# A decoder layer with a mixture of experts: one-hot products for the last tokens, a new order for the last batches, and the last expert's rows by products

## The chip, the cores and the metric

One core of a Trainium2 chip runs the whole layer in one launch. The metric is device time in microseconds (us): the median of three runs, 239.16 us before the change (237.54 to 240.02). One further execution was profiled; the rows below come from it.

## What is computed

Eight batches of 128 tokens with 128 features go through causal attention (16 heads), cross-attention to 77 context rows, and a mixture of 8 experts in which each token goes to its two best. Cut to what matters:

```python
x = x + attention(layernorm(x)); x = x + cross_attention(ctx, layernorm(x))
probs, idx = top_k(softmax(layernorm(x) @ gate_w.T), 2)        # 1024 tokens, 8 experts
for k in range(2):
    pos   = cumsum(onehot(idx[:, k]))[token] - 1               # place within the expert
    valid = pos < capacity                                     # capacity 160 per expert and k
    disp[idx[:, k], pos] = x where valid                       # tokens gathered by expert
    out += weight_k * expert(disp)[idx[:, k], pos] where valid # silu(gate) * up, then down
x = x + out
```

## The kernel before

Each expert has SLOTS = 324 places (160 for each k, padded to 3 tiles of 108). The program has two phases.

**Attention phase.** Every engine walks the same steps n (one step is one group of 4 heads, 4 steps a batch), each with four places. The table `PLACE` says at which place after a batch's heads its "chain" runs: `za`, `z` (output projection), `stat2`, `tr2`, `x1T`, `sc2`, `min2`, `p2`, `trp2`, `p2T`, `o2` (cross-attention), `stat3`, `tr3`, `x2T`, `lg` (router), `choice` (top two), `pf` (a product that counts how many earlier tokens chose each expert), `xn3` (the normed rows, written to `rows`), `slots` (the slot of every token). Then GpSimd scatters the batch's rows, with weight and target row appended, to DRAM (`dispatched_rows`) by two indirect DMAs. Engines run in order: a step that waits holds up all that is written behind it. `rows` is double-buffered, so `xn3` of batch b waits for the scatter of batch b-1 and older.

**Expert phase.** When all rows are scattered, SyncE reads them back (`dsp`, one DMA an expert), TensorE transposes them (`dispatch`), ScalarE and VectorE split them into a high and a low part (`dispatch_hi`, `dispatch_lo`), and a loop over i (4 steps an expert, 32 in all) runs: TensorE gate and up products, ScalarE silu (`sg`), VectorE product (`hT`), ScalarE high part (`hT_hi`), VectorE low part (`hT_lo`), TensorE `down` three steps later. ScalarE goes sg(i), hT_hi(i), sg(i+1): sg, hT and hT_hi follow one another. `AT` places the rest: `out_by_d` (i = 4e+6), `by_row` and `weigh` (i = 4e+7). `weigh` writes `eo`, which has two buffers, so weigh(e) waits until the scatters of expert e-2 have landed. GpSimd scatters the rows of `eo` to DRAM (`pairs`), three indirect DMAs an expert. At the end `pairs` is read back to `y_sb` and added to x2 in eight VectorE adds.

**Weights.** They too are split in high and low: `split_hi` on VectorE, `split_lo` on GpSimd behind it, 24 chunks. Chunks 0 to 17 are split during attention, 18 to 20 between the phases, 21 to 23 at i = 1 to 3. GpSimd's first `pairs` scatter stands behind its last `split_lo`. 23 products without use (`WARM`) keep TensorE busy ahead of the first expert.

Of the kernel before, what the change touches and what calls it, by code (L numbers as in the profile page):

```python
# [15 lines left out]
def decoder_layer(nc, x, ctxT, q_w, k_w, v_w, w_w, wkT, wvT, bv, wq, bq, woT, bo, gate_wT,  # L16
# [49 lines left out]
    with ExitStack() as ctx:  # L66
# [41 lines left out]
        x2T = sb("x2T", [P, T])  # L108
# [13 lines left out]
        slot = sb("slot", [P, B, 2], I32)  # L122

        with ExitStack() as attention_phase:
# [26 lines left out]
            bo_bc = sb1("bo_bc", [S2, D])  # L153
            vw_hi = sb1("vw_hi", [P, H * DV], F32R)
# [9 lines left out]
            vo = sb1("vo", [S2, B, D])  # L164
# [4 lines left out]
            s2_sb = sb1("s2_sb", [P, S2])  # L169
            p2 = sb1("p2", [P, S2])  # L170
            p2T = sb1("p2T", [S2, T])
# [6 lines left out]
        dsp = sb("dsp", [P, E, NT, ROW])  # L178
# [8 lines left out]
        y_sb = sb("y_sb", [P, B, 2, D])  # L187

# [3 lines left out]
        GATE, UP, DT, OT, OUT_B = [0, 1], [2, 3], 4, [5, 7], 6  # L192

# [8 lines left out]
        w_hi_ok w_lo_ok dT_ps dT_hi_ok dT_ok g_ps u_ps sg_ok h_ok h_hi_ok h_lo_ok oT_ps oT_ok o_ps eo_ok  # L202
        zeroed sum_ok stored""".split()
# [35 lines left out]
        WARM = (8, 23)  # L239
        STEPS = range(-1, G + 3 + max(PLACE.values()) // 4)  # L240

        def chain_at(n, place, steps):

            at = 4 * n + place
            found = []
            for b in range(B):
                for k in steps:
                    if 4 * (NG * b + NG + 2) + PLACE[k] == at:
                        found.append((b, k))
            return found  # L250
# [38 lines left out]
        def split_w(part, e, k):  # L289

            return w_first[part][:, e, k, :] if e < WR else w_later[:, e - WR, part, k, :]

# [6 lines left out]
        def _(sp):  # L299
# [43 lines left out]
            for e in range(2, E):  # L343
                load_expert(e)
            sp.wait_ge(S["scattered"], 2 * B * 16)
            for e in range(E):
                sp.dma_start(dsp[0:TILE, e, :, :],
                             disp[e * SLOTS:(e + 1) * SLOTS, :].rearrange("(p t) r -> p t r", t=NT)) \
                    .then_inc(rows_in[e], 16)

            for i in range(2):
                sp.wait_ge(added[i], 16 * NT * E // 2)
# [9 lines left out]
        def _(pool):  # L362
# [28 lines left out]
            for i in range(NV):  # L391
# [14 lines left out]
                   channel_multiplier=-1, allow_small_or_imprecise_dtypes=True)  # L406
            g.memset(taken[:, :, :], 0.0)
# [18 lines left out]
            def chain(n, place):  # L426
# [4 lines left out]
                for b, k in chain_at(n, place, ("rstd2", "rstd3", "weights", "scatter")):  # L431
# [4 lines left out]
                    elif k == "weights":  # L436

                        pool.wait_ge(S["ratio_ok"], b + 1)
                        if b:
# [4 lines left out]
                                        ALU.mult).then_inc(S["wts_ok"], 1)  # L444
                    else:
# [32 lines left out]
            for e in range(E):  # L478
                for i in range(NT):
                    pool.wait_ge(S["eo_ok"], NT * e + i + 1)  # L480
                    pool.indirect_dma_start(  # L481
                        out=pairs, out_offset=bass.IndirectOffsetOnAxis(
                            ap=dsp[0:TILE, e, i, D + 1:D + 2].bitcast(I32), axis=0),
                        in_=eo[0:TILE, e % 2, i, :], in_offset=None,
                        bounds_check=2 * N - 1, oob_is_err=False).then_inc(added[e % 2], 16)

        @block.scalar
        def _(act):
# [104 lines left out]
            def dispatch_hi(e):  # L593
                act.wait_ge(S["dT_ps"], e + 1)
                if e >= 2:
                    act.wait_ge(S["u_ps"], FC * (e - 1))
                a.copy(dT_hi[:, e % 2, :], ps[:, DT, 0:SLOTS]).then_inc(S["dT_hi_ok"], 1)

            def out_by_d(e):

                act.wait_ge(S["oT_ps"], e + 1)
                if e:
                    act.wait_ge(S["o_ps"], e)
                a.copy(oT[:, :], ps[:, OT[e % 2], 0:SLOTS]).then_inc(S["oT_ok"], 1)
# [12 lines left out]
            for i in range((E + 2) * FC):  # L617
# [8 lines left out]
                if e < E:  # L626
# [6 lines left out]
            for i in range(2):  # L633
                act.wait_ge(added[i], 16 * NT * E // 2)
# [5 lines left out]
        def _(dve):  # L640
# [114 lines left out]
            def chain_step(b, k):  # L755
# [55 lines left out]
                elif k == "slots":  # L811
# [11 lines left out]
                    v.tensor_tensor(slot[:, b, :], relok[:, :], dump_row[:, b, :], ALU.add) \  # L823
# [60 lines left out]
            for i in range(CHUNKS, 3 * (E - 1)):  # L884
                split_hi(i)
            dispatch_lo(0)
            for i in range(E * FC + 1):
                if i < E * FC:
                    dve.wait_ge(S["sg_ok"], i + 1)
                    dve.wait_ge(S["u_ps"], i + 1)  # L890
                    if i >= 2:
                        dve.wait_ge(S["h_lo_ok"], i - 1)
                    v.tensor_tensor(hT[:, i % 2, :], ps[:, UP[i % 2], 0:SLOTS], sg[:, i % 2, :], ALU.mult) \  # L893
                        .then_inc(S["h_ok"], 1)
                expert_steps(2 * i, (("lo", dispatch_lo),))
                if i:
                    hidden_lo(i - 1)
                expert_steps(2 * i + 1, (("lo", dispatch_lo),))
                if 1 <= i <= 3:
                    split_hi(3 * (E - 1) + i - 1)  # L900

            for i in range(B // 2):
                dve.wait_ge(y_in[i], 16)
                two = x2[:, 2 * i:2 * i + 2, :]
# [4 lines left out]
        def _(pe):  # L909
# [19 lines left out]
            def project(u):  # L929
# [30 lines left out]
                last.then_inc(S["proj_ps"], 1)  # L960

# [72 lines left out]
            def chain(n, place):  # L1034
                for b, k in chain_at(n, place, ("za", "z", "tr2", "sc2", "trp2", "o2", "tr3", "lg", "pf")):
                    chain_step(b, k)
# [75 lines left out]
            def dispatch(e):  # L1112

                pe.wait_ge(rows_in[e], 16)
                if e:
                    pe.wait_ge(S["dT_ok"], e)
                for i in range(NT):
                    last = nc.tensor.transpose(ps[:, DT, i * TILE:(i + 1) * TILE], dsp[0:TILE, e, i, 0:D],
# [3 lines left out]
            def down(i):  # L1122

                e, f = divmod(i, FC)
                pe.wait_ge(S["h_lo_ok"], i + 1)
                if f == 0 and e >= 2:
                    pe.wait_ge(S["oT_ok"], e - 1)
                cols = slice(f * D, (f + 1) * D)
# [5 lines left out]

            def by_row(e):

                pe.wait_ge(S["oT_ok"], e + 1)
                if e:
                    pe.wait_ge(S["eo_ok"], NT * e)
                for i in range(NT):  # L1140
# [6 lines left out]
            pe.wait_ge(S["w_hi_ok"], 3)  # L1147
            for i in range(WARM[1]):
                mm(ps[:, PT, :], split_w(0, 0, 0)[:, 0:P], split_w(0, 0, 0), start=True, stop=True)
            dispatch(0)  # L1150
            for i in range((E + 2) * FC):
                e, f = divmod(i, FC)
                if e < E:
                    if f == 0:
                        pe.wait_ge(S["dT_ok"], e + 1)
                        pe.wait_ge(S["w_lo_ok"], 3 * (e + 1))
# [11 lines left out]
                expert_steps(2 * i + 1, (("rows", dispatch), ("by_row", by_row)))  # L1168

# [43 lines left out]
```

## Time and profile before

| | us |
|---|---|
| median of the runs | 239.16 |
| the profiled execution, its own time | 239.65 |
| its span from first to last instruction | 237.8 |
| TensorE busy | 201.9 |
| VectorE, ScalarE, GpSimd busy | 149.7, 151.7, 135.8 |

TensorE is busy for most of the span, but not between the phases nor at the end, so the busy share alone says little here: what counts is who waits for whom at these two places. Starts are counted from the start of the span. A wait in brackets is idle time of that engine just ahead of the instruction, with what ended it.

### The profile page before, as it was taken

The numbers are of one execution on the slowest core, as the hardware profiler recorded it, in microseconds if no ns is written. First come the engines' busy times: TensorE is split into PE (matmuls) and PEld (weight loads), VectorE is DVE, ScalarE is ACT, GpSimd is POOL, SyncE is SP. The second block draws the span as 40 slices with busy tenths as digits, with TensorE's granted clock in tenths as the row PEclk, the third lists the DMA queues.
The fourth block names the chain that finished last, engine by engine and source line by source line (L and its number), as shares of the span: only waits on it lengthen the run. The fifth ranks groups of instructions, "written<-read, shape, count | busy, mean of one in ns | idle before, by whom it ended". The sixth has DMA issues, their size and how long they took to land.

```text
span 237.8 us, 4717 instructions
## 1 busy us (share of the span) xinstructions
PE 201.9 (85%) x1353; PEld 162.2 (68%) x1353; DVE 149.7 (63%) x635; ACT 151.7 (64%) x508; POOL 135.8 (57%) x190
## 2 busy tenths in 40 slices
PE   5588999999997799999999697839699999999200
PEld 5566777877875677878767475727587999999100
DVE  1445966875996996866879656443198666666005
ACT  2478865979798479799797783220366887877200
POOL 3632344667789679756568877457442544555710
PEclk9999999999999999999999979755999999999855
DMA  6999500302121030400000040000600010100035
GB/s 200 340 304 231 142 1 3 101 33 91 45 88 71 12 122 25 132 24 3 1 22 4 24 132 14 11 22 24 199 30 0 27 26 20 29 28 14 23 92 180
DMA packets 15652, 17.19 MB, mean 72 GB/s; under 512 B 2318, under 2 KB 10673, under 8 KB 15628
## 3 DMA queue, kind: packets, MB, share of 16 engines
q1 hardware_dynamic: 13388, 13.81, 19.0%
q0 software_dynamic: 1664, 2.05, 2.9%
q10 hardware_dynamic: 576, 1.05, 1.3%
q8 instruction: 11, 0.18, 0.3%
q14 instruction: 13, 0.11, 0.1%
HBM read 11.93 MB, written 5.31 MB: 73 GB/s over the span
## 4 chain that ended last, share of the span: by engine, by line
PE 58%; DVE 13%; DMA 7%; issue 7%; POOL 7%; ACT 5%; POOLq 1%; SPq 1%; DVEq 0%; ACTq 0%
PE ps L970 10%; PE ps L925 8%; PE ps L927 7%; PE ps L926 7%; PE ps L1050 6%; PE ps L997 6%; PE ps L981 5%; DMA vw_sb<-v_w 3%; POOL dispatched_rows L456 2%; PE ps L1018 2%; POOL p_sb L465 2%; DVE hT L893 2%; DMA y_sb<-pairs 2%; DVE hT_lo L881 2%; PE ps L1065 1%
## 5 line engine op out<-in xcount | busy, mean ns | idle before, releaser
L465 POOL TENSOR_TENSOR p_sb<-p_sb,sinv 128x512 f32<-128x512 f32 x32 | 34.1, 1065 | 29.3 <-DVE sinv L711 29.2
L540 ACT ACTIVATE p_sb<-s_sb,smin 128x128 f32<-128x128 f32 x128 | 49.9, 397 | 0.5 <-DVE smin L702 0.5
L481 POOL DMA_INDIRECT pairs<-eo,dsp x24 | 23.8, 992 | 23.3 <-ACT eo L612 18.1
L970 PE MATMUL ps<-t_sb,xnT 128*128 128x512 f32 x64 | 34.8, 626 | 1.3 <-ACT t_sb L519 0.8
L702 DVE CUSTOM_DVE_ANT_0 s_sb<-ps,causal 128x128 f32<-128x128 f32 x128 | 29.5, 286 | 6.3 <-PE ps L970 6.1
L925 PE MATMUL ps<-xnT_lo,A_hi 128*128 128x256 f32 x64 | 28.4, 444 | 1.6 <-DVE A_lo L682 1.3
L519 ACT COPY t_sb<-ps 128x512 f32<-128x512 f32 x32 | 18.6, 585 | 16.8 <-PE ps L927 16.2
L540 ACT ACTIVATION_READ_ACCUMULATOR p_sb<-s_sb,smin 128x1 f32 x128 | 24.9, 194 | 0.0
L893 DVE TENSOR_TENSOR hT<-ps,sg 128x324 f32<-128x324 f32 x32 | 15.8, 494 | 14.2 <-ACT sg L623 13.5
L456 POOL DMA_INDIRECT dispatched_rows<-rows,slot x16 | 17.0, 1059 | 8.8 <-issue 6.2
L981 PE MATMUL ps<-ident,p_sb 128*128 128x128 f32 x128 | 19.9, 279 | 2.0 <-POOL p_sb L465 1.9
L997 PE MATMUL ps<-pT_sb,v_sb 128*64 128x128 f32 x256 | 21.5, 290 | 0.0
L630 ACT CAST hT_hi<-hT 128x324 fp32r<-128x324 f32 x32 | 14.9, 465 | 9.3 <-DVE hT L893 8.9
L981 PEld LDWEIGHTS ps<-ident,p_sb 128*128 128x128 f32 x128 | 15.4, 144 | 6.3 <-POOL p_sb L465 3.9
L415 POOL TENSOR_TENSOR w_lo<-w_raw,w_hi 128x512 fp32r<-128x512 f32 x15 | 19.1, 1273 | 0.0
L881 DVE TENSOR_TENSOR hT_lo<-hT,hT_hi 128x324 fp32r<-128x324 f32 x32 | 18.0, 563 | 0.3 <-ACT hT_hi L630 0.3
L927 PE MATMUL ps<-xnT_hi,A_lo 128*128 128x256 f32 x64 | 18.0, 282 | 0.0
L926 PE MATMUL ps<-xnT_hi,A_hi 128*128 128x256 f32 x64 | 18.0, 281 | 0.0
L925 PEld LDWEIGHTS ps<-xnT_lo,A_hi 128*128 128x128 f32 x64 | 12.1, 190 | 8.4 <-issue 7.9
L1050 PE MATMUL ps<-ww_sb,yT_sb 128*128 128x128 f32 x128 | 17.3, 293 | 0.0
L997 PEld LDWEIGHTS ps<-pT_sb,v_sb 128*64 128x64 f32 x256 | 13.6, 138 | 4.8 <-issue 3.3
L1050 PEld LDWEIGHTS ps<-ww_sb,yT_sb 128*128 128x128 f32 x128 | 16.7, 210 | 0.0
(166 smaller groups left out, 532.5 us busy)
## 6 DMA issues: line engine op xcount, KB each, us to landing
w_raw<-wgT SPq DMA_DIRECT2D x8, 256.0 KB, 2.8
w_raw<-wuT SPq DMA_DIRECT2D x8, 256.0 KB, 3.3
w_raw<-wdT SPq DMA_DIRECT2D x8, 256.0 KB, 3.8
dispatched_rows<-blank SPq DMA_DIRECT2D x3, 438.8 KB
dsp<-dispatched_rows SPq DMA_DIRECT2D x8, 164.5 KB
pairs<-blank SPq DMA_DIRECT2D x1, 1024.0 KB, 8.9
x_sb<-x SPq DMA_DIRECT2D x4, 128.0 KB, 4.2
qw_sb<-q_w ACTq DMA_DIRECT2D x2, 256.0 KB, 4.1
```

Of the source, the lines that this page charges most:

```text
L465: g.tensor_tensor(p_sb[:, n % 4, :, :], p_sb[:, n % 4, :, :], sinv[:, n % 4, :].unsqueeze(2).to_broadcast([P, GH, T]), ALU.mult) \
L481: pool.indirect_dma_start(out=pairs, out_offset=bass.IndirectOffsetOnAxis(ap=dsp[0:TILE, e, i, D + 1:D + 2].bitcast(I32), axis=0), in_=eo[ ...
L540: last = a.activation(p_sb[:, n % 4, h, :], s_sb[:, n % 2, h, :], ACT.Exp, bias=smin[:, n % 4, h:h + 1], scale=-1.0, accum_out=ssum[:, n % ...
L702: last = v.tensor_tensor_reduce(out=s_sb[:, n % 2, h, :], in0=ps[:, SC[n % 2], h * T:(h + 1) * T], in1=causal[:, :], scale=1.0, scalar=3e3 ...
L881: v.tensor_tensor(hT_lo[:, e % 2, f, :], hT[:, i % 2, :], hT_hi[:, e % 2, f, :].bitcast(F32), ALU.subtract).then_inc(S["h_lo_ok"], 1)
L925: mm(out_ap, w_hi_ap, m_lo_ap, start=start, stop=False)
L926: mm(out_ap, w_hi_ap, m_hi_ap, start=False, stop=False)
L927: return mm(out_ap, w_lo_ap, m_hi_ap, start=False, stop=stop)
L970: mm(ps[:, SC[n % 2], :], xnT[:, b, :], t_sb[:, t:t + GH // TH, :, b % 2, :].rearrange("p a h t -> p (a h) t"), start=True, stop=True).the ...
L981: last = nc.tensor.transpose(ps[:, PT, j * T:(j + 1) * T], p_sb[:, n % 4, j, :], ident[:, :])
L997: last = mm(ps[r:r + DV, YB, col:col + T], v_sb[:, b % 2, GH * g + j, :], pT_sb[:, n % 2, j, :], start=True, stop=True)
L1050: last = mm(ps[:, m, 0:D], yT_sb[:, b % 2, p, :], ww_sb[:, p, :], start=(p == 0), stop=(p == NP - 1))
```

## The change

1. **One-hot products.** For batches 6 and 7 (`BY_HAND`) and experts 0 and 1 (`FILLED`) rows are not scattered. `slots` writes the slots as one-hot matrices `oh_slot` (four VectorE operations a batch), and TensorE adds `rows x oh_slot` (`fill_batch`) onto the rows of batches 0 to 5, which are read from DRAM earlier and brought in by products with the identity (`fill`, put ahead of `pf` of batch 7). `fill_found` finds each slot's weight and target row by 12 small products, issued ahead of the first gate product; `merge_found` adds them in on VectorE at i = 1 to 3. The other six experts go through DRAM as before. `WARM` drops from 23 to 3.
2. **New order.** `PLACE_6` moves the chain of batch 6 later, between that of batch 7; `PLACE_7` moves `za` of batch 7 ahead of the last heads' `attend`.
3. **Weight splits.** Chunks 18 to 22 are split at i = 4, 6, 8, 10, 12. The last chunk is not split. GpSimd then writes `token` (1024 numbers) and only then begins to scatter to `pairs`.
4. **Last expert.** Its hidden values stay fp32 (`h_last`), its down product gives rows directly (`down_last`), and 24 fp32 products with one-hot matrices `to_token` (made at i = 16 to 21 on VectorE) bring its rows to their tokens (`back_ps`). It is not scattered to `pairs`.
5. Some small tiles share memory with dead ones; a few tables are written early on GpSimd.

The core of the diff:

```diff
-        WARM = (8, 23)
+        WARM = (8, 3)
+        PLACE_6 = dict(PLACE, stat2=5, rstd2=5, tr2=7, x1T=8, sc2=10, min2=10, p2=12, trp2=15, p2T=16, o2=19,
+                       stat3=20, rstd3=21, tr3=21, x2T=21, lg=23, choice=23, ratio=24, xn3=25, pf=25, weights=25,
+                       slots=26, scatter=27)
+        PLACE_7 = dict(PLACE, za=-2)
...
-            for i in range(CHUNKS, 3 * E):
+            for i in range(CHUNKS, SPLITS):
                 split_lo(i)
+            pool.wait_ge(S["u_ps"], 1)
+            g.iota(token[:, :, :], pattern=[[1, B], [B, T]], base=0, channel_multiplier=0,
+                   allow_small_or_imprecise_dtypes=True).then_inc(S["token_ok"], 1)
...
+                    link(v.tensor_tensor(slotf[:, :], relok[:, :], dump_row[:, b, :], ALU.add))
+                    for e in range(FILLED):
+                        for c, cols in enumerate((slice(0, CAP), slice(CAP, SLOTS))):
+                            last = v.tensor_scalar(oh_slot[:, b % 2, e, cols], iota_s[:, cols], float(e * SLOTS),
+                                                   slotf[:, c:c + 1], ALU.add, ALU.is_equal)
+                        last.then_inc(S["oh_slot_ok"], 1)
...
+                if i >= SPLIT_AT and i < SPLIT_AT + 2 * (SPLITS - CHUNKS) and i % 2 == SPLIT_AT % 2:
+                    split_hi(CHUNKS + (i - SPLIT_AT) // 2)
...
+                for i in range(NT):
+                    mm(ps[:, DT_OF[e], i * TILE:(i + 1) * TILE], held(e)[0:TILE, i, 0:D], ident[0:TILE, 0:TILE],
+                       start=(i == 0), stop=False)
...
+                for i in range(NT):
+                    at = 4 * (e * NT + i)
+                    for b in BY_HAND:
+                        last = mm(ps[0:TILE, FOUND_B, at:at + 4], oh_slot[:, b % 2, e, i * TILE:(i + 1) * TILE],
+                                  meta[:, b % 2, :], start=(b == BY_HAND[0]), stop=(b == B - 1))
...
+            for e in range(FILLED):
+                fill_batch(e, BY_HAND[0])
             for i in range(WARM[1]):
-                mm(ps[:, PT, :], split_w(0, 0, 0)[:, 0:P], split_w(0, 0, 0), start=True, stop=True)
-            dispatch(0)
+                mm(ps[:, SC[0], :], split_w(0, 0, 0)[:, 0:P], split_w(0, 0, 0), start=True, stop=True)
+            for e in range(FILLED):
+                fill_batch(e, B - 1)
+            for e in range(FILLED):
+                fill_found(e)
...
+                    last = mm(ps[0:TILE, LAST_B[i], 0:D], h_last[:, f, i * TILE:(i + 1) * TILE],
+                              w_raw[:, LAST % 2, 2, f * D:(f + 1) * D], start=(f == 0), stop=(f == FC - 1))
...
+                for b in (2 * i, 2 * i + 1):
+                    for j in range(NT):
+                        last = mm(ps[:, BACK[i], b % 2 * D:(b % 2 + 1) * D], to_token[0:TILE, j, b, :],
+                                  eo[0:TILE, LAST % 2, j, :], start=(j == 0), stop=(j == NT - 1))
+                last.then_inc(S["back_ps"], 1)
```

## Rows read from the trace of the kernel before

**Rows 1.** Timeline, between the phases: start, length, engine, line, operation, wait before.
```profile
158.96 0.59 PE L1072 MATMUL ps<-gw_centred,x2T 128*128 128x8 f32 x2 [0.35 <-ACT x2T L560]
160.58 0.19 PE L1079 MATMUL ps<-oh,before 128*128 128x16 bf16 x1 [1.03 <-DVE oh L804]
160.84 0.17 DVE L814 TENSOR_TENSOR prod<-ps,oh 128x16 f32<-128x16 f32 x1
161.72 0.16 DVE L823 TENSOR_TENSOR slot<-relok,dump_row 128x2 int32<-128x2 f32 x1
...
169.21 0.50 PE L1118 MATMUL ps<-ident,dsp 108*128 108x108 f32 x3 [0.76 <-DMA dsp<-dispatched_rows]
170.76 0.41 PE L925 MATMUL ps<-dT_lo,w_hi 128*128 128x324 f32 x1 [1.05 <-DVE dT_lo L875]
172.02 0.49 DVE L893 TENSOR_TENSOR hT<-ps,sg 128x324 f32<-128x324 f32 x1 [1.31 <-ACT sg L623]
```
**Rows 2.** Busy time by stretch: PE, PEld, DVE, ACT, POOL, clock share, DMA.
```profile
158.00:160.00 2.00, 1.07 (x3) 0.68 (x3) 0.93 (x7) 0.28 (x2) 0.80 (x2) 0.50 0.10 33
164.00:166.00 2.00, 2.00 (x7) 1.53 (x6) 0.00 (x0) 0.00 (x0) 1.79 (x2) 0.60 0.21 71
```
**Rows 3.** One line's fp32 products (first to last start), at either clock.
```profile
L1050 PE MATMUL ps<-ww_sb,yT_sb x16: 274/275/276, 124.7 to 126.4; 128*128 128x128 f32 x16
L1050 PEld LDWEIGHTS ps<-ww_sb,yT_sb x16: 192/330/333, 150.0 to 152.6; 128*128 128x128 f32 x16
```
**Rows 4.** Timeline, TensorE at the last heads.
```profile
148.26 0.33 PE L1068 MATMUL ps<-ident,x 128*128 128x128 f32 x1 [0.45 <-DVE x L782]
148.52 1.12 PE L997 MATMUL ps<-pT_sb,v_sb 128*64 128x128 f32 x8
150.02 2.94 PE L1050 MATMUL ps<-ww_sb,yT_sb 128*128 128x128 f32 x16
```
**Rows 5.** Timeline, VectorE in the first expert, at i = 2 and 3.
```profile
176.60 0.48 DVE L893 TENSOR_TENSOR hT<-ps,sg 128x324 f32<-128x324 f32 x1
177.01 1.38 DVE L881 TENSOR_TENSOR hT_lo<-hT,hT_hi 128x324 fp32r<-128x324 f32 x1
178.32 0.41 DVE L835 CAST w_later<-w_raw 128x512 fp32r<-128x512 f32 x1
178.65 0.48 DVE L893 TENSOR_TENSOR hT<-ps,sg 128x324 f32<-128x324 f32 x1
```
**Rows 6.** Timeline, GpSimd: filling a tile, and the last split.
```profile
12.63 0.41 POOL L408 MEMSET blank<- 128x387 f32 x1
...
178.81 1.29 POOL L415 TENSOR_TENSOR w_later<-w_raw,w_later 128x512 fp32r<-128x512 f32 x1 [0.77 <-DVE w_later L835]
```
**Rows 7.** Timeline: hT at i = 12, and the third expert's weigh at i = 15.
```profile
190.65 0.49 DVE L893 TENSOR_TENSOR hT<-ps,sg 128x324 f32<-128x324 f32 x1 [0.70 <-ACT sg L623]
194.99 0.88 ACT L612 ACTIVATE eo<-ps,dsp 108x128 f32<-108x128 f32 x3
```
**Rows 8.** DMA issues: count and median us to landing.
```profile
pairs<-eo,dsp POOLq DMA_INDIRECT x24, 2.3
```
**Rows 9.** Timeline: hT at i = 28 and the gate product of i = 30.
```profile
214.55 0.49 DVE L893 TENSOR_TENSOR hT<-ps,sg 128x324 f32<-128x324 f32 x1 [0.77 <-ACT sg L623]
215.84 0.31 PE L925 MATMUL ps<-dT_lo,w_later 128*128 128x324 f32 x1
```
**Rows 10.** Timeline, the end: weigh(6), the last scatters of experts 6 and 7, first add.
```profile
218.59 0.88 ACT L612 ACTIVATE eo<-ps,dsp 108x128 f32<-108x128 f32 x3
222.37 0.99 POOL L481 DMA_INDIRECT pairs<-eo,dsp  x1 [0.30 <-issue]
226.25 0.98 POOL L481 DMA_INDIRECT pairs<-eo,dsp  x1 [0.30 <-issue]
232.33 0.43 DVE L905 TENSOR_TENSOR x<-x,y_sb 128x256 f32<-128x256 f32 x1 [11.98 <-DMA y_sb<-pairs]
```

More of the change, by code:

```diff
@@ L344, in _ @@
                 load_expert(e)
+            sp.wait_ge(S["scattered"], 2 * BY_HAND[0] * 16)
+            for e in range(FILLED):
+                sp.dma_start(held(e)[0:TILE],
+                             disp[e * SLOTS:(e + 1) * SLOTS, :].rearrange("(t p) r -> p t r", t=NT)) \
+                    .then_inc(rows_in[e], 16)
             sp.wait_ge(S["scattered"], 2 * B * 16)
-            for e in range(E):
-                sp.dma_start(dsp[0:TILE, e, :, :],
+            for e in range(FILLED, E):
+                sp.dma_start(held(e)[0:TILE],
                              disp[e * SLOTS:(e + 1) * SLOTS, :].rearrange("(p t) r -> p t r", t=NT)) \
@@ L960, in project, with fill, fill_batch, fill_found @@
                 last.then_inc(S["proj_ps"], 1)
+            def fill(e):
+                pe.wait_ge(rows_in[e], 16)
+                if e == 0:
+                    pe.wait_ge(S["pt_ok"], G)
+                else:
+                    pe.wait_ge(S["slot_ok"], B - 1)
+                for i in range(NT):
+                    mm(ps[:, DT_OF[e], i * TILE:(i + 1) * TILE], held(e)[0:TILE, i, 0:D], ident[0:TILE, 0:TILE],
+                       start=(i == 0), stop=False)
+            def fill_batch(e, b):
+                pe.wait_ge(S["oh_slot_ok"], FILLED * (b - BY_HAND[0]) + e + 1)
+                pe.wait_ge(S["xn3_ok"], b + 1)
+                last = mm(ps[:, DT_OF[e], 0:SLOTS], rows[:, b % 2, 0, 0:D], oh_slot[:, b % 2, e, :],
+                          start=False, stop=(b == B - 1))
+                if b == B - 1:
+                    last.then_inc(S["dT_ps"], 1)
+            def fill_found(e):
+                pe.wait_ge(S["meta_ok"], 2)
+                for i in range(NT):
[3 more added lines that the diff above has]
+                                  meta[:, b % 2, :], start=(b == BY_HAND[0]), stop=(b == B - 1))
+                if e == FILLED - 1:
+                    last.then_inc(S["meta_ps"], 1)
             def scores(n):
@@ L1035, in chain @@
                 for b, k in chain_at(n, place, ("za", "z", "tr2", "sc2", "trp2", "o2", "tr3", "lg", "pf")):
+                    if b == B - 1 and k == "pf":
+                        for e in range(FILLED):
+                            fill(e)
                     chain_step(b, k)
@@ L1112, in dispatch @@
             def dispatch(e):
+                if e < FILLED:
+                    return
                 pe.wait_ge(rows_in[e], 16)
[L1115 to L1116 removed]
+                pe.wait_ge(S["dT_ok"], e)
                 for i in range(NT):
[L1118 removed]
+                    last = nc.tensor.transpose(ps[:, DT, i * TILE:(i + 1) * TILE], held(e)[0:TILE, i, 0:D],
                                                ident[0:TILE, 0:TILE])
@@ L1124, in down @@
                 e, f = divmod(i, FC)
+                if e == LAST:
+                    down_last(f)
+                    return
                 pe.wait_ge(S["h_lo_ok"], i + 1)
@@ L1133, in down, with down_last @@
                     last.then_inc(S["oT_ps"], 1)
+            def down_last(f):
+                pe.wait_ge(w_in[LAST % 2], 48 * (LAST // 2 + 1))
+                pe.wait_ge(S["h_ok"], LAST * FC + f + 1)
+                for i in range(NT):
+                    if f == 0 and i == NT - 1:
+                        pe.wait_ge(S["oT_ok"], LAST)
+                    last = mm(ps[0:TILE, LAST_B[i], 0:D], h_last[:, f, i * TILE:(i + 1) * TILE],
+                              w_raw[:, LAST % 2, 2, f * D:(f + 1) * D], start=(f == 0), stop=(f == FC - 1))
+                    if f == FC - 1:
+                        last.then_inc(S["last_ps"], 1)
             def by_row(e):
+                if e == LAST:
+                    return
                 pe.wait_ge(S["oT_ok"], e + 1)
```

157 lines of the change are left out of this document (129 added, 28 removed).

## The prediction, made before the changed kernel was run

> **What bounds the kernel now.** I read the page first, then the chain that ended last, then the timeline where that chain leaves TensorE. It does so twice. Between the phases the router product of batch 7 ends at 159.55, `pf` starts at 160.58, the slot is written by 161.88, and then come the scatter, its landing and the read back: the first rows reach TensorE at 169.21, the first gate product starts at 170.76 and hT(0) at 172.02 [rows 1]. That is 11.2 us from router to gate. At the end weigh(6) starts at 218.59, but the first add only at 232.33, behind the scatters of experts 6 and 7 [rows 10]. In between, the expert loop runs at TensorE's pace: hT(28) ends at 215.04 and the gate product that needs it starts at 215.84, so hT may be 0.8 us late at no cost [rows 9]. In the first expert that is not so: there a split costs fully. hT(2) to hT(3) takes 2.05 us, since hT_lo takes 1.38 beside GpSimd's split, and the cast comes on top [rows 5].
>
> **1. The last heads.** `attend` of the last heads starts at 148.52, behind the transpose of x2 of batch 6, which waited for VectorE [rows 4]. In the new order this step is gone from there and `za` of batch 7 (half of the 2.94 us) comes first; after the copy only `z` is left. I take 1.2 us earlier (0 to 2).
>
> **2. Batch 6 inside the chain of batch 7.** Now steps of batch 6 are met one by one: its router product, choice and `pf` stand ahead of the transpose of p2, and its xn3 and slots ahead of stat3 of batch 7. Its slots are five operations from 160.84 to 161.88, 0.2 us each [rows 1], plus three small ones (0.5 us) and four one-hot writes of about 162 elements. No such write is in the trace; it lies between 0.16 us (the slot write [rows 1]) and 0.48 (a 324-element operation [rows 5]); I take 0.25, nearer the middle. So slots take 2.5 us, of which about 1.2 are uncovered; the product behind `pf` loses 0.8 and the score product 0.5, minus 0.4 that these waited before: 2.1 us later (1 to 3.5). Steps 1 and 2 leave the router product 0.9 us later, at 160.4.
>
> **3. From router to gate.** TensorE's own queue now sets this. Its fp32 products are two instructions each. Sixteen instructions of 128 columns start over 1.7 us, 0.11 each, at full clock (2.4 GHz), and over 2.6 us, about 0.2 at the lower clock (1.2 GHz) mixed with some full [rows 3]. The clock was at 0.50 here; TensorE worked on from 160.58 and the mean of 164 to 166 is 0.60, so it rose about 5 us after [rows 1, 2]. The queue is: `fill`, 12 instructions at 0.2 = 2.4; `pf` 0.3; `fill_batch` of batch 6, 4 of 324 columns, 0.54 each at the low clock (0.11 x 324/128 x 2) = 2.2; that is 5 us, so the clock rises here; 3 WARM 0.6; `fill_batch` of batch 7, 4 x 0.27 = 1.1; `fill_found`, 24 instructions with 108 columns of weights, not in the trace. Bounds: 0.05 and 0.2 each (a quarter of the one row and the low end of the other); I take the full-clock row, 0.1, so 2.4. Sum 9.0 us. The two splits of expert 0's rows (1.55 us from 169.21 to 170.76 [rows 1]) lie under the last two. The one-hots of batch 7 are ready near 165.5, just before TensorE comes to them, also with xn3's wait for the scatter of batch 6. Gate(0) starts at 169.4, 1.4 us earlier (bounds 1 later, 4.5 earlier). ScalarE's table load now lies under `fill_found`, so hT(0) gains 1.5. Expert 2's rows need 7.3 us from slot to TensorE [rows 1] and come at 173.9, TensorE asks at 174.6: hidden, but with only 0.7 to spare, so a larger gain ahead would be given back here.
>
> **4. The first expert.** Three splits go from i = 1 to 3, where each cost about 0.5 (2.05 against the 1.37 of sg, hT, hT_hi, less what fits); `merge_found` is eight operations of 0.2 in VectorE's gaps. Gain 1.3. The five splits at i = 4 to 12 now meet a loop with 0.8 us to spare [rows 9]; each delays hT by 0.3 to 0.7, and I charge 0.2 in all. Together +1.1 (0 to 1.5).
>
> **5. The scatter to pairs begins late.** This is the largest term. GpSimd has its last `split_lo` now at i = 12. Count from the start of hT(12): VectorE does hT, hT_lo, dT_lo and the cast (1.65), GpSimd the split (1.29 [rows 6]), the 1024 tokens (387 elements took 0.41 [rows 6], so about 1.0; between 0.4 and 1.1), 0.4 of issue, then the three scatters of expert 0, the third 2.6 after the first (1.29 each, from 222.37 to 226.25 [rows 10]), which lands 2.3 later [rows 8]. That is 9.3 us. weigh(2) must have it and stands at i = 15, 4.3 us after hT(12) [rows 7]. ScalarE therefore stops for 5.0 us with hT_hi(15) and sg(16) queued behind, so VectorE and TensorE stop too. TensorE has at most 0.8 in hand [rows 9]: 4.2 lost. Then one-hots at i = 16 to 21 (512 elements, taken as the 0.41 us cast [rows 5]; lower bound 0.16) add 0.4, as the slack is used up, and the splits' lateness another 0.4. Term: -5.0 (-3.5 to -6). It happens once: GpSimd needs 3.9 us an expert and an expert takes 6, so it catches up.
>
> The Trainium skill (GPSIMD Engine Reference, Key points) says that GpSimd shares its SBUF interfaces with VectorE, with contention for VectorE instructions that have two SBUF inputs or run in a two-port mode. The trace agrees: hT_lo, 1.38 us beside a split [rows 5]. By that rule the iota too could hold hT_lo at i = 13, by at most its 1 us; the sum would be unchanged, for ScalarE waits longer anyway.
>
> **6. The end.** Expert 7 is not scattered. The read back may follow the third scatter of expert 6 (222.37) as it now follows 226.25: 3.9 us earlier, adds from 228.4 [rows 10]. The new products must be done by then: `down_last` 24 x 0.11 = 2.6 us from 218.4, weigh 0.9 to 221.9, then 48 instructions x 0.11 = 5.3 to 227.2 and an add of 0.4. They fit with 0.8 to spare at full clock. At 0.2 each they would end at 231.5 and leave 0.5 of gain. +3.9 (0.5 to 4).
>
> **Sum.** +1.5 +1.1 -5.0 +3.9 = 1.5 us less. The profiled execution's own time is 239.65 (span 237.8), so 238.1 there; the median of the runs is 0.49 lower, so 237.6. The measurement can tell about 1% (2.4 us) from no change.
>
> **Rivals.**
> - *A: the stall is smaller or hidden* (GpSimd reaches the scatters earlier, or the queue ahead of the gate is shorter because the clock is full): for it speaks that four of my queue terms are bounds; against it, that i = 12 to i = 15 is fixed in the code. With half the stall and 1.5 us more ahead of the gate: 237.6 - 2.5 - 1.5 = 233.6. Chance 0.33.
> - *B: batch 6 in the chain of batch 7 and the fp32 queue ahead of the gate cost more than the trip through DRAM.* One mechanism: TensorE's in-order queue at 1.2 GHz. At 0.2 us an instruction `fill_found` takes 4.8, and with `fill_batch` and WARM at the low clock (+1.7) gate(0) starts 4.1 us later than in the sum: 241.7, slower by over 1%. It decides from 4 us on. The clock rose before with denser work, which speaks for it a little. Chance 0.12.
> - *C: the products at the end bound it* (0.2 us an instruction): 3.4 more, 241.0. TensorE comes from full-rate work, against it. Chance 0.07.
> - *D: the change does not do what it says*: expert 2's rows come late and hold TensorE at i = 4, since they still go the whole way through DRAM. Up to 3 us given back, 239.5. Chance 0.08.
>
> My forecast, 237.6, has 0.40. A's cases run from 232.5 to 236.7. Range 233.5 to 241.0: it leaves out the strong end of A and of B. The forecast's own range is 236 to 239. Chances: faster by over 1% (below 236.8) 0.40, A and a little of the forecast; within 1% 0.48; slower (above 241.6) 0.12.
>
> **What would show it.** Right: ScalarE idle for 4 to 6 us just before eo of expert 2, released by a DMA or GpSimd, and GpSimd's first `pairs` scatter after hT(12); TensorE busy without a gap from the router product of batch 7 to the first gate product, some 9 us, of which `fill_found` 2.4; `z` of batch 7 done near 151.8; adds released by y_sb, not by TensorE, about 10 us after weigh(6). Wrong: no wait ahead of weigh(2), low clock in the first gates or in the last products, an idle TensorE for dsp at i = 4.

## The result and the profile after

The changed kernel takes 244.14 us (median of 4 runs, 243.51 to 245.01); the kernel before took 239.51 in the same comparison. The ratio is 1.0211, 95% interval 1.0141 to 1.0282: slower by 1.4 to 2.8%, outside the predicted 233.5 to 241.0. The profiled execution has a span of 242.9 us (before 237.8); it is the longest of the four runs (245.01). Medians here and below are of all runs, but the ratios leave out every run that is more than 1.5% above the fastest of its kernel, and the profiled executions of e9 and e10 are two such runs, so that only stretches inside them are read.

The largest term of the prediction is in the profile much as forecast. ScalarE, timeline around weigh(2) (i = 15):

```profile
196.76 0.43 ACT L692 ACTIVATE sg<-ps 128x324 f32<-128x324 f32 x1
201.72 0.88 ACT L681 ACTIVATE eo<-ps,dsp 108x128 f32<-108x128 f32 x3 [4.53 <-DMA pairs<-eo,dsp_filled]
```

The bracket of the second line says it: ScalarE stood for 4.53 us until expert 0's scatters had landed. GpSimd's timeline shows why they were late, behind the last split and the 1024 tokens:

```profile
194.09 1.29 POOL L469 TENSOR_TENSOR w_later<-w_raw,w_later 128x512 fp32r<-128x512 f32 x1 [2.20 <-DVE w_later L918]
195.33 1.03 POOL L535 IOTA token<- 128x1024 f32 x1
196.56 1.09 POOL L541 DMA_INDIRECT pairs<-eo,dsp_filled  x1 [0.21 <-issue]
197.96 1.02 POOL L541 DMA_INDIRECT pairs<-eo,dsp_filled  x1 [0.30 <-issue]
199.29 0.99 POOL L541 DMA_INDIRECT pairs<-eo,dsp_filled  x1 [0.30 <-issue]
```

From hT(12) at 192.37 to eo at 201.72 are 9.35 us; the prediction had 9.3. VectorE (timeline) then shows hT(4), hT(15) and hT(16), and what the splits inside the loop do to hT_lo (i = 5; compare [rows 5]):

```profile
179.19 0.49 DVE L1010 TENSOR_TENSOR hT<-ps,sg 128x324 f32<-128x324 f32 x1 [0.18 <-ACT sg L692]
...
180.41 0.42 DVE L918 CAST w_later<-w_raw 128x512 fp32r<-128x512 f32 x1
180.74 0.49 DVE L1010 TENSOR_TENSOR hT<-ps,sg 128x324 f32<-128x324 f32 x1
181.15 1.42 DVE L964 TENSOR_TENSOR hT_lo<-hT,hT_hi 128x324 fp32r<-128x324 f32 x1
182.70 0.50 DVE L1010 TENSOR_TENSOR hT<-ps,sg 128x324 f32<-128x324 f32 x1
...
197.22 0.50 DVE L1010 TENSOR_TENSOR hT<-ps,sg 128x324 f32<-128x324 f32 x1 [0.47 <-ACT sg L692]
...
203.32 0.50 DVE L1010 TENSOR_TENSOR hT<-ps,sg 128x324 f32<-128x324 f32 x1 [5.20 <-ACT sg L692]
```

How much time the loop has in hand is the time from the end of hT(i-2) to the gate product of i, which needs it. Here it is at i = 11, hT(9) and then the gate product: 0.06 us. In the kernel before it is 0.80 at the same place (186.82 to 187.62).

```profile
187.35 0.48 DVE L1010 TENSOR_TENSOR hT<-ps,sg 128x324 f32<-128x324 f32 x1
187.89 0.41 PE L1051 MATMUL ps<-dT_lo,w_hi 128*128 128x324 f32 x1
```

At the last heads (TensorE's timeline; it answers to [rows 4]) `za` of batch 7 stands ahead of `attend` as planned, but `z` ends at 154.01, not at the 151.8 of the prediction:

```profile
149.53 2.05 PE L1210 MATMUL ps<-ww_sb,yT_sb 128*128 128x128 f32 x8
151.51 0.66 PE L1154 MATMUL ps<-pT_sb,v_sb 128*64 128x128 f32 x8
...
152.85 1.16 PE L1210 MATMUL ps<-ww_sb,yT_sb 128*128 128x128 f32 x8 [0.42 <-ACT yT_sb L586]
```

Between the phases, TensorE's timeline is a queue without a gap, as forecast, but it is longer (it answers to [rows 1]):

```profile
161.22 0.60 PE L1232 MATMUL ps<-gw_centred,woT_sb 128*128 128x8 f32 x2 [0.35 <-ACT woT_sb L620]
161.67 2.88 PE L1096 MATMUL ps<-ident,dsp_filled 108*128 108x108 f32 x12
164.34 0.22 PE L1239 MATMUL ps<-oh,before 128*128 128x16 bf16 x1
...
164.44 2.51 PE L1103 MATMUL ps<-oh_slot,rows 128*128 128x324 f32 x4
...
166.27 1.96 PE L1333 MATMUL ps<-w_hi 128*128 128x512 f32 x3
...
168.03 1.49 PE L1103 MATMUL ps<-oh_slot,rows 128*128 128x324 f32 x4
...
169.35 2.35 PE L1114 MATMUL ps<-meta,oh_slot 128*108 128x4 f32 x24
...
171.56 0.40 PE L1051 MATMUL ps<-dT_lo,w_hi 128*128 128x324 f32 x1
```

Its clock, from the view by stretch (columns as in [rows 2]), stays at the lower level until about 168, falls again in the first gate products, and once more after the stall:

```profile
166.00:168.00 2.00, 2.00 (x5) 1.33 (x4) 1.26 (x7) 0.00 (x0) 0.15 (x2) 0.50 0.00 0
168.00:170.00 2.00, 2.00 (x13) 1.53 (x11) 0.50 (x1) 0.97 (x2) 1.60 (x2) 0.88 0.13 41
...
172.00:174.00 2.00, 2.00 (x9) 2.00 (x9) 0.64 (x2) 0.87 (x3) 0.00 (x0) 0.50 0.41 106
...
200.00:204.00 4.00, 0.13 (x1) 0.13 (x1) 0.68 (x2) 2.04 (x7) 3.08 (x4) 0.83 0.13 34
204.00:208.00 4.00, 4.00 (x15) 4.00 (x16) 3.93 (x11) 2.29 (x7) 3.09 (x4) 0.50 0.12 31
```

The end (timeline; it answers to [rows 10]): weigh(6), expert 6's last scatter, the products that bring expert 7's rows back, the first add.

```profile
226.88 0.88 ACT L681 ACTIVATE eo<-ps,dsp 108x128 f32<-108x128 f32 x3 [0.34 <-PE ps L1323]
...
230.10 5.60 PE L1363 MATMUL ps<-eo,to_token 108*128 108x128 f32 x48 [0.64 <-issue]
230.67 0.98 POOL L541 DMA_INDIRECT pairs<-eo,dsp  x1 [0.30 <-issue]
...
237.42 0.43 DVE L1031 TENSOR_TENSOR x<-x,y_sb 128x256 f32<-128x256 f32 x1 [1.26 <-DMA y_sb<-pairs]
```

Set side by side, as the time of each mark after minus before (a minus is earlier):

| mark | forecast | measured |
|---|---|---|
| router product of batch 7 | +0.9 | +2.3 (161.22 against 158.96) |
| first gate product | -1.4 | +0.8 |
| hT(0) | -1.5 | +1.3 |
| hT(4) | -2.8 | +0.5 |
| hT(15) | -2.6 | +2.3 |
| hT(16) | +1.6 | +6.7 (203.32 against 196.60) |
| hT(31) | +2.4 | +8.0 (226.62 against 218.64) |
| first add | -1.5 | +5.1 |

### The profile page after: what moved, and what is told of

Read it like the earlier page. It is cut to its first block, busy times and chain, and to the rows that moved or that the text cites. A ratio compares the mean times of both kernels' runs of the same rounds, so it can differ in the third digit from the quotient of the medians.

```text
span 242.9 us, 4909 instructions
## 1 busy us (share of the span) xinstructions
PE 214.5 (88%) x1428; PEld 175.3 (72%) x1428; DVE 157.5 (65%) x662; ACT 149.4 (61%) x503; POOL 134.7 (55%) x197
## 4 chain that ended last, share of the span: by engine, by line
PE 62%; DVE 12%; POOL 8%; issue 7%; DMA 5%; ACT 3%; POOLq 1%; DVEq 0%; ACTq 0%
PE ps L1127 10%; PE ps L1051 8%; PE ps L1052 8%; PE ps L1053 8%; PE ps L1154 6%; PE ps L1210 6%; PE ps L1138 4%; PE ps L1175 2%; POOL dispatched_rows L513 2%; POOL p_sb L522 2%; DMA y_sb<-pairs 2%; PE ps L1044 2%; PE ps L1103 2%; DMA x_sb<-x 1%; DVE hT_lo L964 1%
## 5 line engine op out<-in xcount | busy, mean ns | idle before, releaser
L579 ACT COPY t_sb<-ps 128x512 f32<-128x512 f32 x32 | 18.6, 585 | 16.9 <-PE ps L1053 16.3
L1010 DVE TENSOR_TENSOR hT<-ps,sg 128x324 f32<-128x324 f32 x28 | 13.8, 494 | 15.1 <-ACT sg L692 9.8
L541 POOL DMA_INDIRECT pairs<-eo,dsp x15 | 15.1, 1008 | 12.4 <-ACT eo L681 9.0
L469 POOL TENSOR_TENSOR w_later<-w_raw,w_later 128x512 fp32r<-128x512 f32 x8 | 10.3, 1285 | 18.4 <-DVE w_later L918 18.4
L699 ACT CAST hT_hi<-hT 128x324 fp32r<-128x324 f32 x28 | 13.0, 465 | 11.9 <-DVE hT L1010 11.8
L1051 PE MATMUL ps<-dT_lo,w_hi 128*128 128x324 f32 x40 | 14.6, 364 | 4.2 <-DVE hT L1010 4.2
L1154 PEld LDWEIGHTS ps<-pT_sb,v_sb 128*64 128x64 f32 x256 | 13.9, 140 | 5.0 <-issue 3.5
```

The lines of the kernel that those rows point to most:

```text
L469: g.tensor_tensor(split_w(1, e, k), w_raw[:, e % 2, k, :], split_w(0, e, k).bitcast(F32), ALU.subtract).then_inc(S["w_lo_ok"], 1)
L1051: mm(out_ap, w_hi_ap, m_lo_ap, start=start, stop=False)
L1154: last = mm(ps[r:r + DV, YB, col:col + T], v_sb[:, b % 2, GH * g + j, :], pT_sb[:, n % 2, j, :], start=True, stop=True)
```

## The experiments

Each e-kernel was timed against the kernel before on its own chip, so the ratios are compared, and medians of different chips only with care: e1 to e4 ran on one chip, e5 to e8 on a second, e9 to e12 on a third. Most of the intervals overlap with those of their neighbours, so for the small differences the profile has to speak.

**e1, expert 0's and 1's scatters between the splits.** GpSimd's order alone:

```diff
+            for i in range(CHUNKS, CHUNKS + 3): split_lo(i)
+            scatter_pairs(0)
+            for i in range(CHUNKS + 3, SPLITS): split_lo(i)
+            scatter_pairs(1)
+            g.iota(token ...)
```

> The changed kernel with one difference in GpSimd's order: expert 0's three pairs scatters stand between split_lo(20) and split_lo(21), expert 1's behind split_lo(22), and token is written after them. Theory (term 5: weigh(2) waits for expert 0's scatters): ScalarE's 4.5 us wait ahead of eo of expert 2 goes, hT(15) to hT(16) falls from 6.1 to about 1.6 us, TensorE's clock stays full at i = 16 to 19 (it was 0.50 after the stall), and the kernel is 5 to 6 us faster than the changed one, near 238.5. Rival (the stall only took time that the loop would have lost anyway, since scatters are late in any order): the wait moves to weigh(3) or to the end and under 2 us are gained, 242 to 243.

240.02 us, ratio 1.0101 (1.0015 to 1.0186): 1.1% or 2.6 us under the changed kernel's ratio, with intervals that overlap (the medians are 4.1 us apart). ScalarE's timeline has eo of expert 2 without a wait:

```profile
197.10 0.43 ACT L699 ACTIVATE sg<-ps 128x324 f32<-128x324 f32 x1
197.44 0.88 ACT L688 ACTIVATE eo<-ps,dsp 108x128 f32<-108x128 f32 x3
```

hT(15) to hT(16) is 1.47 us, and the clock is 1.00 in the stretch 204 to 208, where it was 0.50. The mechanism holds: the wait is gone and does not come back at a later weigh. The size is below the 5 to 6 us expected, by either measure; GpSimd's later split now delays hT at i = 12 (2.91 us to the next one), which takes some back.

**e2, the old places.** `PLACE_6 = PLACE`, `PLACE_7 = PLACE`.

> The changed kernel with PLACE_6 and PLACE_7 equal to PLACE, so batch 6's chain and za of batch 7 stand where they stood before. Theory that the new order costs more than it gives (batch 6's steps are met one by one in batch 7's chain): 1 to 2 us faster than the changed kernel, 242.0 to 243.0, with the router product of batch 7 about 1.5 us earlier. Rival that the new order is worth its place (za ahead of attend and no transpose of x2 in front of it): 0.5 to 2 us slower, 244.6 to 246.

240.21 us, ratio 1.0117 (1.0028 to 1.0206). That is 0.9% or 2.3 us under the changed kernel's ratio, near what was expected, but the intervals overlap. The stall is untouched (4.52 us). Router product to gate takes 9.60 us against 10.34, and router product to first add 74.94 against 76.20. The profile has the router product of batch 7 4.4 us earlier, at 156.86; but that of e5, whose program up to there is the same, has it at 160.43, so most of these 4.4 us need not be the order (see below, on the clock).

**e3, fill_found behind the first gate and up products.**

> The changed kernel with the 12 fill_found products issued behind the gate and up products of i = 0 instead of ahead of them. Theory that TensorE's queue sets the first gate product and fill_found (24 instructions, 2.35 us) is the part of it that covers nothing: dT_lo is ready at 169.97, so the first gate product comes 1.6 us earlier, hT(0) 1 to 1.6 us earlier, 242.5 to 243.1. Rival that the first expert is bound by the clock and by expert 2's rows: hT(4) comes at the same time as before and the time stays within 0.5 us of 244.1.

242.90 us, ratio 1.0191 (1.0083 to 1.0300). The first gate product follows the router product by 8.95 us, 1.4 less, yet hT(1) comes 3.19 us after hT(0) instead of 1.62. The 2.35 us are moved, not hidden, and the time cannot be told from the changed kernel's. The theory was right on the gate, and here it does not matter.

**e4, three chunks split between the phases, two at i = 5 and 7.**

```diff
+            for i in range(CHUNKS, CHUNKS + 3):
+                split_hi(i)
             dispatch_lo(0)
...
-                if i >= SPLIT_AT and i < SPLIT_AT + 2 * (SPLITS - CHUNKS) and i % 2 == SPLIT_AT % 2:
-                    split_hi(CHUNKS + (i - SPLIT_AT) // 2)
+                if i in (5, 7):
+                    split_hi(CHUNKS + 3 + (i - 5) // 2)
```

> The changed kernel with weight chunks 18 to 20 split on VectorE between the phases, as before the change, and chunks 21 and 22 at i = 5 and 7. Theory that the five splits inside the loop cost 1.5 to 2 us beside the stall, since each holds hT_lo for 0.7 to 0.9 us: GpSimd reaches the first pairs scatter some 5 us earlier, the stall shrinks to 0 to 0.5, and the loop from hT(4) to hT(15) loses 1 to 1.5 us less; in all 6.5 to 8 us faster than the changed kernel, 236 to 237.6. Rival that splits are hidden by the 0.8 us that hT may be late: the same gain as from moving the scatters alone, 5 to 6 us, 238 to 239.

235.65 us (10 runs), ratio 0.9919 (0.9867 to 0.9971). From 1.0211 to 0.9919 are 2.9%, about 7 us of 239.5 (1.0211 - 0.9919 = 0.0292), with intervals far apart, and 0.8% faster than before. GpSimd's timeline:

```profile
168.97 3.74 POOL L469 TENSOR_TENSOR w_later<-w_raw,w_later 128x512 fp32r<-128x512 f32 x3
...
185.81 1.27 POOL L541 DMA_INDIRECT pairs<-eo,dsp_filled  x1 [0.20 <-issue]
```

The first scatter is 10.8 us earlier, and ScalarE does not wait. VectorE's timeline has hT(4) and hT(15):

```profile
177.56 0.49 DVE L1012 TENSOR_TENSOR hT<-ps,sg 128x324 f32<-128x324 f32 x1 [0.18 <-ACT sg L692]
...
193.57 0.50 DVE L1012 TENSOR_TENSOR hT<-ps,sg 128x324 f32<-128x324 f32 x1 [0.47 <-ACT sg L692]
```

That is 16.0 us, against 18.0 in the changed kernel and 16.3 before. The splits inside the loop therefore cost near 2 us beside the stall, and the rival that they are hidden falls.

**e5, e4 with the old places.**

> The changed kernel with both edits that gained: PLACE_6 and PLACE_7 equal to PLACE, chunks 18 to 20 split between the phases and 21, 22 at i = 5 and 7. Theory that the two costs lie at different places and add (3.9 us and 8.5 us against the changed kernel): 231 to 233, faster than the kernel before by 2.5 to 3%, first gate product near 166.5, no wait ahead of weigh(2). Rival that the earlier gate is given back, because expert 2's rows, which still go through DRAM, or the splits between the phases now hold TensorE: 234 to 236, with TensorE idle for dsp at i = 4.

234.44 us, ratio 0.9837 (0.9751 to 0.9923). The time misses the 231 to 233 expected. But in the ratios the gains do add: 3.7% under the changed kernel, where e2 and e4 had 0.9 and 2.9. The expectation had been worked out from medians of different comparisons, in which e2's looked like 3.9 us. TensorE does not wait for dsp, so the rival met the time and not the cause; the first gate product is at 169.41, not near 166.5, because the router product is at 160.43 in this profile. Against e4 alone the intervals overlap.

**e6, e5 with fill_found later.**

> As e5, with fill_found behind the gate and up products of i = 0. Theory from the earlier run of that edit (hT(0) earlier by 1.9 us but hT(1) later by 0.4: the 2.35 us only moved behind the first products, which ran at full clock there): within 0.7 us of e5. Rival that the earlier start counts once the phases are no longer stalled: 1 to 2 us faster than e5.

235.07 us (10 runs), ratio 0.9932 (0.9888 to 0.9975). The median is within 0.7 us of e5's, the ratio 1% above it with intervals that overlap. No gain; hT(1) again waits, 3.19 us after hT(0).

**e7, e5 with za of batch 7 early.** `PLACE_6 = PLACE`, `PLACE_7` as changed.

> As e5, with za of batch 7 ahead of the last attend (PLACE_7 as in the changed kernel), batch 6's chain in the old place. Theory that it is batch 6's chain inside batch 7's that costs, and za early gains what the idle stretch holds: 0 to 1 us faster than e5. Rival that za early is part of the cost (it holds attend and so copy_y and z): 0.5 to 1.5 us slower than e5.

233.24 us, ratio 0.9837 (0.9780 to 0.9894), the same ratio as e5: the early `za` neither gains nor costs what can be measured. Against e4 (0.9919) the only difference is batch 6's chain, worth 0.8% with intervals that just overlap.

**e8, the kernel before with the new order alone.**

> The kernel before with the new order alone (PLACE_6, PLACE_7), without one-hot products. Theory that the order costs by itself, because batch 6's steps are met one by one in batch 7's chain (without the one-hot writes, 1.2 us less than in the changed kernel): 0.5 to 2.5 us slower than before, 239 to 241.5. Rival that the order is right for the kernel before and only the one-hot writes in batch 6's slots spoil it: 0.5 to 2 us faster than before, 236.5 to 238.

242.68 us, ratio 1.0235 (1.0177 to 1.0294). The order costs by itself, and the 2.35%, some 5.6 us, are more than twice the most that was expected. VectorE and TensorE timelines:

```profile
161.34 0.18 DVE L813 TENSOR_TENSOR oh<-iota_e,idxf 128x16 bf16<-128x16 f32 x1
163.26 0.42 DVE L800 TENSOR_SCALAR rows<-x,mv,rstd 128x256 f32<-128x256 f32 x1 [1.74 <-DMA dispatched_rows<-rows,slot]
```
```profile
159.95 0.60 PE L1081 MATMUL ps<-gw_centred,x2T 128*128 128x8 f32 x2 [0.35 <-ACT x2T L569]
...
172.03 0.80 PE L1127 MATMUL ps<-ident,dsp 108*128 108x108 f32 x3 [3.27 <-DMA dsp<-dispatched_rows]
173.88 0.64 PE L934 MATMUL ps<-dT_lo,w_hi 128*128 128x324 f32 x1 [1.05 <-DVE dT_lo L884]
```

Batch 6's scatter now ends so late that `xn3` of batch 7 waits 1.74 us for it. In the kernel before the two scatters stand apart. Router to gate grows from 11.8 to 13.9 us, and TensorE, idle for longer, does the first gate products at a granted clock of 0.50 (stretch 174 to 176). The changed kernel has the same wait:

```profile
164.62 0.42 DVE L861 TENSOR_SCALAR rows<-x,mv,rstd 128x256 f32<-128x256 f32 x1 [1.83 <-DMA dispatched_rows<-rows,slot]
```

There it does not set the gate, for the one-hots that follow are written by 167.06 and TensorE takes them up at 168.03. So the size of e8's loss cannot be carried over to the changed kernel.

**e9, e7 without the 3 WARM products.**

> The kernel of e7 (batch 6's chain in the old place, za early, splits between the phases) without the 3 WARM products ahead of fill_batch of batch 7. They took 1.1 to 2 us of TensorE's queue. Theory that the queue sets the first gate product: it comes 0.5 to 1.2 us earlier unless the one-hots of batch 7 are late, time 232 to 233.5. Rival that the WARM products pay through the clock: fill_found or the first gate products then run at 0.50 of the clock and the time is 0.5 to 2 us above e7's 233.2.

232.81 us, ratio 0.9766 (0.9715 to 0.9817), the lowest of all and 2.3% under the kernel before, but its interval overlaps with e7's. Router to gate is 8.46 us, against 9.42 in e7; the clock was full in the gate products all the same. So the queue theory holds for the gate. It does not hold for the time: from the router product to hT(4) it takes 16.28 us, against 16.36 in e7. The first expert now runs into GpSimd's three splits, and hT_lo takes 1.64 us where e7 has 0.69:

```profile
172.30 3.78 POOL L467 TENSOR_TENSOR w_later<-w_raw,w_later 128x512 fp32r<-128x512 f32 x3
...
174.80 1.64 DVE L962 TENSOR_TENSOR hT_lo<-hT,hT_hi 128x324 fp32r<-128x324 f32 x1
```

**e10, e7 with the last expert as before.**

> The kernel of e7 with the last expert as before the change: hidden values split, rows turned and scattered to pairs, no token, to_token or back products; chunk 23 is split at i = 9. Theory (term 6 of the prediction, 3.9 us from the three scatters of expert 7, of which about 3 were measured): the first add comes 3 to 4 us later after weigh(6), 13.7 us against 10.5, time 2.5 to 4 us above e7: 235.7 to 237.2. Rival that the one-hots, the fp32 products and the slower landing take most of it back: within 1.5 us of e7.

237.32 us, ratio 0.9932 (0.9862 to 1.0002). weigh(6) and the first add, in e10 and then in e7:

```profile
218.36 0.89 ACT L676 ACTIVATE eo<-ps,dsp 108x128 f32<-108x128 f32 x3
...
232.30 0.43 DVE L1021 TENSOR_TENSOR x<-x,y_sb 128x256 f32<-128x256 f32 x1 [12.17 <-DMA y_sb<-pairs]
```
```profile
217.22 0.88 ACT L679 ACTIVATE eo<-ps,dsp 108x128 f32<-108x128 f32 x3 [0.34 <-PE ps L1323]
...
228.03 0.42 DVE L1031 TENSOR_TENSOR x<-x,y_sb 128x256 f32<-128x256 f32 x1 [1.53 <-DMA y_sb<-pairs]
```

That is 13.94 us against 10.81. The last expert by products is worth 3.1 us in the trace, as expected, and about 1% in the ratios, with intervals that overlap.

**e11, e7 without the one-hot products for experts 0 and 1.** `FILLED = 0`, `WARM = (8, 23)`, all rows by DRAM.

> The kernel of e7 without one-hot products for experts 0 and 1: all eight experts' rows go through DRAM as before the change, with 23 WARM products. Theory that the one-hot path is worth little, because TensorE's fp32 queue (about 10 us from router product to gate) replaces the 11.8 us of the trip: 0.5 to 2.5 us above e7, 233.7 to 235.7, router to gate 11.3 to 11.8 us. Rival that it is worth the 4 us or more that the DRAM trip seems to hold: 237 or more.

235.70 us, ratio 0.9895 (0.9850 to 0.9941). Router to gate is 11.72 us against 9.42. As expected, the one-hot path removes the trip but puts TensorE's own queue there: 2.3 us in the trace up to the gate, 3.3 up to hT(4) (19.68 against 16.36; e11's first gate products ran at a clock of 0.50), 0.6% in the ratios, within their intervals.

**e12, e7 with fill(0) and fill(1) in earlier gaps.**

> The kernel of e7 with fill(0) issued behind the transpose of p2 of batch 7 and fill(1) behind its o2 product, where TensorE waits for ScalarE or VectorE, instead of both ahead of pf of batch 7. Theory that the 12 fill instructions (2.9 us at the lower clock, 1 us of it covered) delay pf, and that the new places cover more than half: router to gate 1 to 2.4 us shorter, time 231.5 to 232.8. Rival that they delay o2 and the transpose of x2 as much as they free pf: within 0.7 us of e7's 233.2.

236.28 us, ratio 0.9907 (0.9845 to 0.9969). The expectation missed: no gain on e7, and the intervals overlap. TensorE's timeline:

```profile
160.80 0.19 PE L1238 MATMUL ps<-oh,before 128*128 128x16 bf16 x1 [1.03 <-DVE oh L872]
...
164.48 2.34 PE L1103 MATMUL ps<-oh_slot,rows 128*128 128x324 f32 x4
```

`pf` does start 1.6 us after the router product instead of 3.1. But TensorE idles once more ahead of it, and `fill_batch` of batch 7, 1.25 us in e7, takes 2.34 here at the lower clock. What the queue lost the clock took, 9.69 us from router to gate.

**All profiles side by side.** Where a profile has its router product depends on more than the edit (see the last section), so the two right-hand columns count from there, in us.

| kernel | ratio | to the first gate product | to the first add |
|---|---|---|---|
| before | 1 | 11.80 | 73.37 |
| changed | 1.0211 | 10.34 | 76.20 |
| e1 | 1.0101 | 10.31 | 71.33 |
| e2 | 1.0117 | 9.60 | 74.94 |
| e3 | 1.0191 | 8.95 | 76.10 |
| e4 | 0.9919 | 10.19 | 68.62 |
| e5 | 0.9837 | 8.98 | 66.85 |
| e6 | 0.9932 | 8.04 | 67.71 |
| e7 | 0.9837 | 9.42 | 66.80 |
| e8 | 1.0235 | 13.93 | 77.22 |
| e9 | 0.9766 | 8.46 | 66.41 |
| e10 | 0.9932 | 9.45 | 69.98 |
| e11 | 0.9895 | 11.72 | 68.92 |
| e12 | 0.9907 | 9.69 | 67.43 |

Of the 5.1 us that the changed kernel's first add comes late, 2.8 arise behind the router product. The splits' place alone (e4) takes 7.6 off.

## Why the prediction was wrong

The forecast was 237.6 and the median 244.14. The sum of 1.5 us less came out as 5.1 us more in the profile, 6.6 us apart; the steps in order:

- **Step 1, the last heads: wrong in its direction.** `z` of batch 7 was to be done near 151.8 and was done at 154.01, against 152.96 before: 1.1 us later instead of 1.2 earlier. One step of batch 6 was gone from there, but others now stand in its place: TensorE waited 1.04 us for batch 6's x (146.32) and 0.90 for VectorE's copy of pT (147.54), where before it had waited 0.80 and 0.45; and `za` took 2.05 us, not half of the 2.94, as nearly all of it fell into the low clock (0.52 in 149.5 to 151.5). How much of it is the order stays open: e8, with the order alone, has 153.89, but profiles of one and the same order lie 3 us apart here (see below).
- **Step 2, batch 6 inside batch 7's chain: 1.2 us for 2.1.** From the end of `z` to the router product it took 7.2 us, and 6.0 before. That batch 6's steps would be met one by one was right (slots of batch 6 took 158 to 160 on VectorE, as forecast). Steps 1 and 2 together put the router product 2.3 us late, for 0.9: two misses that partly offset each other.
- **Step 3, router to gate: 9.7 us instead of 9.0**, from the end of the router product, as the sum counts. Most prices held or were too high: `fill` 2.7 for 2.4, `fill_batch` of batch 6 1.8 for 2.2, of batch 7 1.3 for 1.1, `fill_found` 2.2 for 2.4. What was mis-sized is WARM, 1.8 for 0.6. My sum had the clock rise ahead of it; in the profile it rose near 168 (0.50 in 166 to 168, 0.88 in 168 to 170), so WARM ran at half rate. The clock fell again at 172 and cost another 0.6 us to hT(0) (1.80 us from gate to hT(0), 1.24 in e7). This is the mechanism of rival B, at a part of its price: the 4.8 us that it gave `fill_found` were 2.2. B's claim that the one-hot path costs more than the trip is not borne out: e11, without it, needs 11.72 us to the gate and e7 9.42, though their ratios cannot be told apart. Its other half, that batch 6's new place costs, is what e8 shows for the kernel before.
- **Step 4, the first expert: 0.8 us for 1.3; the splits at i = 4 to 12: the step that failed most.** I charged them 0.2, and 0.4 for their lateness in step 5. hT(4) to hT(15) grew by 1.7. The charge rested on 0.8 us in hand, read at i = 28 to 30 [rows 9], and that was not there. In the kernel before, the time in hand was 0.05 to 0.14 us at i = 4 to 7, behind the splits of i = 1 to 3, and 0.7 to 1.4 only from i = 8 to 18. In the changed kernel it stays between 0.05 and 0.53 from i = 3 to 18. Each split holds hT_lo for 0.7 to 0.9 us beside GpSimd and adds its cast, and the next comes before the loop has won anything back. In e4, with two splits, 0.6 to 0.7 us are in hand at i = 8 to 10, and the loss is gone. hT_lo took 1.42 us beside a split, which agrees with the rule of the Trainium skill (GPSIMD Engine Reference, Key points) on the shared SBUF interfaces. Whether the iota holds hT_lo is hardly met: in the changed kernel (195.33 to 196.36) one came at 196.27 and took 0.49, and in e1 one of 0.48 us, begun 0.09 before the iota, ran beside it.
- **Step 5, the stall: the mechanism right, the number in part by luck.** 4.5 us waited and 4.45 us lost between hT(15) and hT(16), for 5.0 and 4.2. The wait was shorter than forecast because the loop ahead of it was slower (4.8 us from hT(12) to where weigh(2) stands, for 4.3), and the loss larger because 0.1 us was in hand at i = 16 and not 0.8; the two offset each other. e1 and e4 remove the stall. What followed was underestimated: from hT(16) to hT(20) 1.35 us more than before, where the forecast had 0.8 for all that comes behind. After its idle 4 us TensorE worked at 0.50 of the clock (204 to 208) beside the one-hots. From hT(16) to hT(20) it took 7.3 us; without a stall e1 needs 6.7, e4 6.2 and the kernel before 6.0, so about half of it is the stall's.
- **Step 6, the end: 2.9 us for 3.9.** The mechanism held: the adds waited for y_sb, and the products fitted. The third scatter to the first add took 6.75 us, not the 6.08 of [rows 10], and weigh(6) itself waited 0.3. e10 gives 3.1.

The misses add up to the 6.6 us: 1.4 up to the router product, 0.8 to the gate, 0.6 to hT(0), 0.5 to hT(4), 1.6 to hT(15), 0.2 in the stall, 0.5 behind it, 1.0 at the end. So no single error decides. The largest is the reading of slack: 0.8 us read late in the loop were taken for its middle, and spent on the splits, on the stall and on lateness. The second is the clock, which was low in three new places: at WARM, in the first gate products and behind the stall. A, the likelier rival, is ruled out by the stall's size. C falls with the adds, which waited for y_sb and not for TensorE. D is not in the profile: TensorE does not wait for dsp at i = 4.

What stays open is how much of e2's gain, and of the lateness ahead of the router product, is the order: e2's profile and e5's differ by 3.6 us before their programs differ.

## What to carry to other kernels

Before work is moved into a loop, follow the in-order engine behind it: here GpSimd's scatters, behind the last split, released a double buffer on ScalarE, and where five splits stood was worth 2.9%, more than any other part of the change that was undone alone. Read slack where the work goes, not where the loop has long been running, and spend it once: it is one account, not one per edit. And a path through DRAM replaced by products on an engine gains only what that engine's queue leaves, at the clock that it has there.

## What the runs showed of the hardware

- **One program, two clocks in the same stretch.** e2 and e5 are the same program up to the end of the attention phase. View by stretch, e2 and then e5, 140 to 144:

```profile
140.00:144.00 4.00, 3.52 (x37) 2.75 (x35) 3.28 (x16) 2.27 (x10) 3.30 (x7) 1.00 0.32 116
```
```profile
140.00:144.00 4.00, 4.00 (x17) 3.22 (x15) 2.50 (x13) 2.46 (x10) 1.54 (x4) 0.50 0.43 150
```

  With 37 products against 17 in the same 4 us, the router product of batch 7 is at 156.86 in one and at 160.43 in the other. The same order thus gives profiles 3.6 us apart, more than most terms of the sum. It is no single case: the two profiles with a clock of 1.00 from 136 to 152, e2 and e12, have `z` of batch 7 done at 150.2 and 151.0, the other twelve between 152.3 and 156.2. The low clock and the late mark go together; what sets off the low clock is not shown.
- **Products of 4 columns cost as much as products of 128.** 24 fp32 instructions with 108 columns of weights and 4 moving ones took 2.35 us, 0.1 each at a clock near 1, as much as the instructions of 128 columns in [rows 3].
- **Beside a GpSimd operation on 512 numbers, a VectorE operation of 324 took two to four times as long.** hT_lo took 0.49 us alone, and beside a split 1.18 to 1.42 in the changed kernel, 1.64 in e9 and up to 1.84 in e1.
